# Layer 3's start in a four-layer graph kernel: counts reloaded in pieces, tables made bank by bank

## The edit

- The counts return in 96 pieces of 128 partitions x 256 words, one behind each of the first 96 steps' landed gathers, on SyncE's queue; their place in memory is laid out by partition.
- ScalarE copies the projections out of PSUM, bank by bank, and `a` is stored in four parts; VectorE cuts `tab` bank by bank, each as it is copied.
- VectorE cuts x and makes the one-hot matrices of the first two steps ahead of that; TensorE's first `near2` waits for x's parts and the copies only, the first `target` for all of `tab3`.
- The first three lists of ids are asked for before the second layer's last loop.
- At the end of the second layer the sum with x and bias is begun ahead, the copy out of PSUM goes into the multiply, and the relu into the add behind it.

```diff
--- before.py
+++ after.py
@@ -61,6 +61,9 @@
 RING = 8 * 512 // P
 NAB = 8
 AB = N // NAB
+HALF = NB * AB // 2
+PIECE = HALF // (NIX * GS)
+NPIECE = (NAB - 2) * 2 * NIX * GS
 PAIRS = NB // 2
 TAIL = N - NB * KVOL
 LEFT = P - KVOL
@@ -87,7 +90,7 @@
         x3_dram = nc.dram_tensor("x3_table", (N, C), F32, kind="Internal").ap()
         ids_dram = nc.dram_tensor("step_ids", (NT, IDW), BF16, kind="Internal").ap()
         spill_dram = nc.dram_tensor("xl_rows", (P, NQ, G * C), F32, kind="Internal").ap()
-        adj_dram = nc.dram_tensor("adjacency", (NAB, P, NB * AB), F32, kind="Internal").ap()
+        adj_dram = nc.dram_tensor("adjacency", (P, NAB, NB * AB), F32, kind="Internal").ap()
 
 
         ident = sb("ident", [P, P])
@@ -347,7 +350,7 @@
                 for r in range(LEFT):
                     load(tail[r * NB:(r + 1) * NB, k * AB:(k + 1) * AB], adjB[KVOL + r:KVOL + r + 1, k, :, :],
                          f"tail_in{k // 2}")
-                load(adj_dram[k], adj[:, k * NB * AB:(k + 1) * NB * AB], "adj_spill")
+                load(adj_dram[:, k, :], adj[:, k * NB * AB:(k + 1) * NB * AB], "adj_spill")
 
 
             wait_next("xl_made")
@@ -359,15 +362,20 @@
 
                 load(idx[u][:, :], srcI[:, bass.ds(batch * GS * G, GS * G)], f"{layer}_idx{u}")
 
-            def batches(body, after):
-
-                def turn(t, following):
+            def batches(body, after, beside=None, turns=0):
+
+                def turn(t, following, also=None):
                     for u in range(NIX):
                         for s in range(GS):
                             body((NIX * t + u) * GS + s, s, NIX * t + u)
+                            if also:
+                                also(t, u * GS + s)
                         following(t, u)
-                turn(0, after[0])
-                with sp.Fori(1, NQ // (NIX * GS) - 1) as t:
+                turn(0, after[0], beside)
+                if beside:
+                    with sp.Fori(1, turns) as t:
+                        turn(t, after[0], beside)
+                with sp.Fori(max(turns, 1), NQ // (NIX * GS) - 1) as t:
                     turn(t, after[0])
                 turn(NQ // (NIX * GS) - 1, after[1])
 
@@ -416,18 +424,25 @@
             steps(sp, respill)
 
 
-            wait_next("a_made")
-            load(a_dram.rearrange("(b p) c -> p b c", p=P), split(rows[:, 0:NB * HID], HID), "a_out")
-            sp.wait_ge(S("a_out"), 16)
+            for k in range(4):
+                wait_next("a_made")
+                load(a_dram.rearrange("(b p) c -> p b c", p=P)[:, k * NB // 4:(k + 1) * NB // 4, :],
+                     split(rows[:, k * 512:(k + 1) * 512], HID), "a_out")
+            sp.wait_ge(S("a_out"), 64)
             sp.wait_ge(S("tables_made"), 2)
-            for k in reversed(range(2, NAB)):
-                load(adj[:, k * NB * AB:(k + 1) * NB * AB], adj_dram[k], "adj_in")
+            adj_halves = adj[:, 0:NB * N].rearrange("p (m c) -> p m c", c=HALF)
+            kept_halves = adj_dram.rearrange("p k (f c) -> p (k f) c", c=HALF)
+
+            def reload(t, j):
+                here = slice(j * PIECE, (j + 1) * PIECE)
+                load(adj_halves[:, bass.ds(t + 4, 1), here].rearrange("p o c -> p (o c)"),
+                     kept_halves[:, bass.ds(t + 4, 1), here].rearrange("p o c -> p (o c)"), "adj_in")
             batches(lambda q, s, i: landed("l2", s, i),
-                    (lambda t, u: indices("l2", u, NIX * (t + 1) + u), lambda t, u: None))
+                    (lambda t, u: indices("l2", u, NIX * (t + 1) + u), lambda t, u: None), reload, 2 * (NAB - 2))
             done(sp, "l2_near_ps", NQ)
             sp.wait_ge(S("agg_made"), 1)
             for k in reversed(range(2)):
-                load(adj[:, k * NB * AB:(k + 1) * NB * AB], adj_dram[k], "adj_in0")
+                load(adj[:, k * NB * AB:(k + 1) * NB * AB], adj_dram[:, k, :], "adj_in0")
             for _ in range(3):
                 wait_next("x_made")
             load(x3_dram.rearrange("(b p) c -> p b c", p=P), x[:, :, :], "x3_out")
@@ -436,7 +451,7 @@
             load(x3t[KVOL:P, :, :], x3_dram[NB * KVOL:N, :].rearrange("(r i) c -> r i c", r=LEFT), "x3t_in")
             wait_next("x_made")
             load(out.rearrange("(b p) c -> p b c", p=P), x[:, :, :], "result_out")
-            for name, n in (("result_out", 1), ("ids_out", 2), ("xl_out", 1), ("a_out", 1), ("x3_out", 1),
+            for name, n in (("result_out", 1), ("ids_out", 2), ("xl_out", 1), ("a_out", 4), ("x3_out", 1),
                             ("adj_spill", NAB)):
                 sp.wait_ge(S(name), 16 * n)
 
@@ -497,7 +512,7 @@
             wait_next("steps_made")
             pool.wait_ge(S("xl_out"), 16)
             gather("l1", xl_dram, slim, "l1_z")
-            pool.wait_ge(S("a_out"), 16)
+            pool.wait_ge(S("a_out"), 64)
             gather("l2", a_dram, wide, "l2_z")
 
         @block.tensor
@@ -511,18 +526,19 @@
                     if b % 4 == 3:
                         last.then_inc(S(made), 1)
 
-            def project(dst, lhs, weight, width, name=None, ready=None, start=True, stop=True):
+            def project(dst, lhs, weight, width, name=None, ready=None, start=True, stop=True, bank_done=None):
 
                 for b in range(NB):
                     if ready and b % 4 == 0:
                         wait_next(ready)
                     last = pe.matmul(dst(b), lhs[:, b * P:(b + 1) * P], weight, start=start, stop=stop,
                                      skip_group_check=True)
+                    if bank_done and b % 4 == 3:
+                        last.then_inc(S(bank_done), 1)
                 if name:
                     last.then_inc(S(name), 1)
 
             def zero_sums():
-                wait_next("sums_free")
                 for k in range(4):
                     pe.matmul(ps[:, k, :], zeros[0:1, 0:P], zeros[0:1, :], start=True, stop=True,
                               skip_group_check=True)
@@ -766,6 +782,7 @@
                                         ident[:, :])
                 last.then_inc(S("ex_in"), 1)
             done(pe, "ex_out", NKB - 1)
+            wait_next("sums_free")
             zero_sums()
 
             def step1b(q, s, i):
@@ -791,8 +808,9 @@
 
             wait_next("x_made")
             transpose_nodes(lambda b: x[:, b, :], C, "xT_ps")
-            project(lambda b: acc[:, b * P:(b + 1) * P], xT[0:C, :], w1a[:, :], P, "proj_ps", "xT_made")
-            project(lambda b: top[:, b * P:(b + 1) * P], xT, w1b[:, :], P, "proj_ps")
+            project(lambda b: acc[:, b * P:(b + 1) * P], xT[0:C, :], w1a[:, :], P, ready="xT_made", bank_done="a_ps")
+            project(lambda b: top[:, b * P:(b + 1) * P], xT, w1b[:, :], P, bank_done="tab_ps")
+            pe.wait_ge(S("a_made"), 4)
             zero_sums()
 
             def near2(q, s):
@@ -807,7 +825,8 @@
                 done(pe, "l2_nearT", q)
                 pe.matmul(ga[s % SLOTS][:, FAR * HID:G * HID], atT[s % SLOTS][:, :], w1a[:, :], start=False, stop=True,
                           skip_group_check=True).then_inc(S("l2_ga"), 1)
-            wait_next("tables_made")
+            pe.wait_ge(S("tab_made"), 4)
+            wait_next("xs3_made")
 
             def targets2(q, s, j, places):
 
@@ -818,6 +837,7 @@
 
             near2(0, 0)
             places = bring_places(0, 1)
+            wait_next("tables_made")
             for j in range(G):
                 targets2(0, 0, j, places)
             turn_near2(0, 0)
@@ -855,7 +875,7 @@
             pe.wait_ge(S("x3t_in"), 32)
             for n, quarter in enumerate((1, 2, 3, 0)):
                 if quarter:
-                    pe.wait_ge(S("adj_in"), 16 * (NAB - 2))
+                    pe.wait_ge(S("adj_in"), 16 * NPIECE)
                 else:
                     pe.wait_ge(S("adj_in0"), 32)
                 done(pe, "xT_made_l3", 3)
@@ -986,6 +1006,8 @@
                 act.activation(pay1b[s][:, :, C:C + H1], split(lg[:, bass.ds(q * G * H1, G * H1)], H1), ACT.Copy) \
                     .then_inc(S("l1b_ex"), 1)
             done(act, "ex_out", NKB - 1)
+            for q in range(AHEAD):
+                bring_ids("l2", q, q)
             steps(act, weights1b)
             done(act, "l1b_sum", NQ - 1)
             for k in range(4):
@@ -993,9 +1015,12 @@
             root(st2[:, :], st2[:, :])
             root(st2[:, :], st2[:, :])
             copy_banks(xT, C, "xT_ps", "xT_made")
-
-            for q in range(AHEAD):
-                bring_ids("l2", q, q)
+            for k in range(4):
+                wait_next("a_ps")
+                act.activation(rows[:, k * 512:(k + 1) * 512], ps[:, k, :], ACT.Copy).then_inc(S("a_made"), 1)
+            for k in range(4):
+                wait_next("tab_ps")
+                act.activation(tab[:, k * 512:(k + 1) * 512], ps[:, 4 + k, :], ACT.Copy).then_inc(S("tab_made"), 1)
 
             def relu(q, s, i):
```

(43 more changed lines are left out.)

## What the kernel has to compute

```python
x = _layernorm(x + _L0_gnn_ref(x, ...))
x = _layernorm(x + _L1_gnn_ref(x, ...))
x = _layernorm(x + _L2_gnn_ref(x, ...))
x = _layernorm(x + _L3_gnn_ref(x, ...))

def _L1_gnn_ref(...):           # its end
    out = agg.reshape(N, H * C) + bias
    h = out + x
    hn = (h - mu) * jax.lax.rsqrt(var + LN_EPS) * gamma + beta
    return jax.nn.relu(hn)

def _L2_gnn_ref(hid, W1, b1, W2, b2, src_idx, dst_idx):
    e = jnp.concatenate([hid[src_idx], hid[dst_idx]], axis=1)
    m = jax.nn.relu(e @ W1 + b1) @ W2 + b2
    s = jax.ops.segment_sum(m, dst_idx, num_segments=n_nodes)
    cnt = jax.ops.segment_sum(jnp.ones((m.shape[0],), dtype=m.dtype), dst_idx, num_segments=n_nodes)
    return s / jnp.maximum(cnt, 1.0)[:, None]

def _L3_gnn_ref(x, edge_index, w_neigh, w_self, b_self):
    agg = jax.ops.segment_sum(x[src], dst, num_segments=num_nodes) / degree
    return agg @ w_neigh.T + x @ w_self.T + b_self
```

## Baseline

| | |
|---|---|
| median of 3 runs | 1877.7 us (1874.86 to 1880.48) |
| the profiled execution | 1867.87 us, span 1866.1 us |
| TensorE busy (matmul) | 1449.7 us, 78% |
| VectorE busy | 1317.9 us, 71% |
| GpSimd busy | 823.0 us, 44% |
| ScalarE busy | 398.8 us, 21% |
| mean granted clock of TensorE | 0.869 |
| DMA | 165.74 MB, mean 89 GB/s |

### One profiled run, no edit

How to read it: one execution, slowest core, us unless ns; L and a number is a source line. 1 busy time by engine, 2 the same in 40 slices (tenths; PEclk the granted TensorE clock), 3 DMA queues, 4 the chain that set the end, 5 groups by cost and what they waited for, 6 DMA issues and landing times.

```text
span 1866.1 us, 61349 instructions
## 1 busy us (share of the span) xinstructions
PE 1449.7 (78%) x21095; PEld 1158.9 (62%) x21096; DVE 1317.9 (71%) x2994; ACT 398.8 (21%) x1130; POOL 823.0 (44%) x831
## 2 busy tenths in 40 slices
PE   4465669947777787777733995589999999999786
PEld 2354532336556666566533995479999999999623
DVE  8766655377777787777788998657777777777602
ACT  0255530011111111111122221023333333333200
POOL 0000000037777777777700000447777777777100
PEclk9655569979999889888975998699999999999887
DMA  1000024225555455444510442373333333333310
GB/s 37 0 0 0 0 92 176 101 59 110 111 110 111 108 110 110 103 110 108 112 26 26 139 140 67 134 259 94 94 93 95 93 93 93 93 93 93 127 23 11
DMA packets 208915, 165.74 MB, mean 89 GB/s; under 512 B 120421, under 2 KB 193522, under 8 KB 206837
## 3 DMA queue, kind: packets, MB, share of 16 engines
q1 hardware_dynamic: 142741, 79.62, 14.7%
q0 software_dynamic: 26112, 40.16, 9.9%
q10 hardware_dynamic: 40032, 45.57, 9.3%
HBM read 126.88 MB, written 37.40 MB: 88 GB/s over the span
## 4 chain that ended last, share of the span: by engine, by line
PE 51%; DMA 19%; DVE 16%; issue 7%; POOL 3%; ACT 2%; SPq 1%; DVEq 0%; ACTq 0%; POOLq 0%
PE ps L550 12%; DMA adj<-xl_table,idx 11%; PE ps L841 8%; PE ps L779 6%; DMA xl_rows<-adj 5%; PE ps L539 5%; PE ps L663 3%; PE ps L863 3%; POOL adj L483 3%; DVE low L1223 3%; PE ps L808 3%; PE ps L647 3%; PE ps L673 2%; ACT adj L918 1%; DMA low<-step_ids 1%
## 5 line engine op out<-in xcount | busy, mean ns | idle before, releaser
L483 POOL DMA_INDIRECT adj<-xl_table,idx x408 | 413.7, 1014 | 518.0 <-DMA idx<-srcI 395.5
L483 POOL DMA_INDIRECT adj<-a_table,idx x408 | 404.9, 992 | 395.5 <-DMA a_table<-adj 252.1
L550 PEld LDWEIGHTS ps<-low,adj 128*128 128x128 bf16 x13152 | 482.3, 101 | 93.9 <-issue 41.8
L550 PE MATMUL ps<-low,adj 128*128 128x64 bf16 x13152 | 515.8, 198 | 24.3 <-DVE adj L1275 22.9
L1275 DVE TENSOR_TENSOR adj<-low,adj 128x512 bf16<-128x512 f16 x1104 | 435.5, 415 | 15.5 <-DMA low<-step_ids 15.4
L539 PE MATMUL ps<-low 128*128 x3288 | 438.6, 211 | 0.0
L539 PEld LDWEIGHTS ps<-low 128*128 128x128 bf16 x3288 | 300.2, 101 | 5.0
L841 PE MATMUL ps<-low 128*128 128x128 f32 x1088 | 246.7, 308 | 0.0
L1476 DVE TENSOR_TENSOR low<-ps,adj 128x384 f32<-128x384 f32 x136 | 75.8, 557 | 146.5 <-PE ps L808 146.5
L713 PE MATMUL ps<-web,low 64*128 64x256 f32 x274 | 99.9, 446 | 96.8 <-ACT low L951 87.8
L647 PE MATMUL ps<-low 128*128 128x128 bf16 x768 | 109.0, 295 | 83.0 <-issue 59.7
(11 more groups left out here) (303 smaller groups left out, 1575.5 us busy)
## 6 DMA issues: line engine op xcount, KB each, us to landing
low<-step_ids ACTq DMA_DIRECT2D x278, 160.0 KB
xl_rows<-adj SPq DMA_DIRECT2D x136, 128.0 KB
adj<-xl_rows SPq DMA_DIRECT2D x136, 128.0 KB, 2.1
adjacency<-adj SPq DMA_DIRECT2D x8, 2048.0 KB, 7.4
adj<-adjacency SPq DMA_DIRECT2D x8, 2048.0 KB, 9.9
adj<-xl_table,idx POOLq DMA_INDIRECT x408
adj<-a_table,idx POOLq DMA_INDIRECT x408
adj<-in_edge_attr_dram SPq DMA_DIRECT2D x278, 16.0 KB
```

Of the source, the lines that this page charges most:

```text
L483: pool.indirect_dma_start(dst(r, j), None, table[:, :], bass.IndirectOffsetOnAxis(idx[u][:, r * G + j:r * G + j + 1], 0)) \
L550: last = pe.matmul(kv[s % SLOTS][:, 0:C], ohS[s % SLOTS][:, b, :], table(part, b), start=b == 0 and part == 0, stop=b == NB - 1 and part = ...
```

## Forecast, written ahead of the run

Bound by VectorE until 1202 us, then DMA returning 12 MB of counts. Norm 3, tables some 12 and seven steps 13 sum to 28 us, less 2 for slower clock and late gathers: 1851.5 us, within 1842 to 1861.

## Measured

The kernel now needs 1.5% less time.

The changed kernel takes 1844.44 us (median of 4 runs, 1842.98 to 1850.73) against 1876.41 us for the kernel before beside it; the ratio is 0.9852, 95% interval 0.982 to 0.9884. The profiled execution took 1842.98 us, its span is 1841.2 us.

A forecast was written before the change was run, and what follows sets the result against it.

The forecast's parts named there:

- the stall was DMA's, and worth 13 us: First L550 to eighth: 12 MB of counts make id lists late; seven steps fall from 42.2 to 29 us, 13 back.
- the pieces make no step longer: Third layer's steps: 12 MB over 96 steps add about 34 GB/s to 93, DMA share 0.38, so no longer steps.
- The strongest objection: Steps, no GpSimd slack: pieces delaying gathers or ids 0.4 us a step lose 38 us, near 1888; chance of slower 0.04.
- that of the tables: Gap behind the projections: tables made near 1192 by the old clock, second step's L550 some 12 us earlier.
- some 8 to 9 us: VectorE's cutting of tab: two 2.29 us subtracts, three casts of about half that, starting when the first bank is copied.
- The 3 us of the norm: Norm ahead of the tables: loses a copy and an add, 1.22 and 1.23 us, and a relu; counted as 3 us.
- the prediction added up 28: Whole change: gains of norm 3 us, tables some 12 and the seven steps 13, summed to 28 us.
- took off 2: First steps: 2 us taken off the sum of 28 for their slower clock and for gathers that come late.
- its 26: Whole change: the predicted gain, the sum of 28 us with 2 taken off.
- the 29 us forecast for the seven steps: Steps from first L550 to eighth, counts spread out: about 5.3 us for the first, 3.9 for the others.
- the forecast: Whole kernel: 1851.5 us, within 1842 to 1861; chance of faster 0.93.

## Looking back

### Why the prediction was right

The main cause of the outcome is that the 12 MB of counts no longer return at once as the third layer's steps begin. In the kernel before, VectorE waited 15.4 us in five steps for lists of ids, and the DMA engines were at a share of 0.98 in the first 18 us of the steps; with the return in 96 pieces there is no such wait, and the seven steps from the second to the ninth take 29.0 us instead of 40.8, 11.8 us less. Putting the bulk return alone back into the changed kernel raised the ratio to the kernel before from 0.9852 to 0.9941, 16.7 us, and the same steps to 43.6 us; putting the pieces alone into the kernel before gave 13.9 us, ratio 0.9926 (0.9898 to 0.9954).

Point by point:

- That the stall was DMA's, and worth 13 us, was right: 11.8 us by the two traces, 11.2 with the pieces alone. TensorE's own waits for the one-hot matrices are 8.8 us of it; the other 3.0 are the same 498 matmuls at a lower granted clock (busy 31.87 us at 0.87, where the changed kernel has 28.86 at 0.94). The lists are asked for on another queue than the counts, and still came late. The Trainium skill, "DMA: Bandwidth & Descriptors", section "Issuing engines are not separate DMA queues", says that DMAs started by ScalarE, SyncE or GpSimd run on the same 16 DMA engines and interleave; the late lists of the bulk return agree with it (17.6 us of waits when it was put back). The layout of the counts in memory changed with the pieces, and no run had one without the other; but the last 4 MB, which both kernels bring back in two transfers of 2 MB behind the steps, fill the engines with either layout (share 1.00 and 430 GB/s before, 1.01 and 427 after), so the new layout by itself is not likely to have made room.
- That the pieces make no step longer was right: from the ninth step to the last, 499.88 us before and 499.88 after, while the DMA rate rose from 92 to 115 GB/s in that stretch. The strongest objection, that the pieces would cost 0.4 us a step for want of slack on GpSimd, did not come about.
- The term mis-sized is that of the tables: the second step's first matmuls were to begin some 12 us earlier, and began 10.0 us earlier, both counted from the norm's end. The prediction put tab's cutting at "some 8 to 9 us" from the first bank's copy on. Cut by bank it is 20 instructions in the place of 5 and took 11.8 us (1177.72 to 1189.48); a kernel that cut it whole behind the last copy took 8.5 us and had the table as early, 20.4 us behind the norm's end against 21.0. So banks gave nothing; what gave 8.0 of the 10.0 us is the work taken out of the gap: putting x's cutting and the first one-hots back behind tab moved the second step 8.0 us later and the time 8.6 us up by the ratios, whose intervals just overlap. The other 2.0 were there with that work put back too; tab is finished 20.8 us behind the norm's end in that kernel and 22.1 in the kernel before. No run had ScalarE's copies alone, so how these 2.0 divide is not shown.
- Why the banks lose: a subtract of 128x512 takes 0.69 us and one of 128x2048 2.29, a cast 0.43 and 1.23. Four of the small ones cost 0.47 (subtract) or 0.49 us (cast) more than the large one, for two subtracts and three casts an estimated 2.4 of the 3.3 us; the rest is in the pauses between more instructions and in single ones that took longer. The Trainium skill, "VectorE: DVE Perf Modes", section "The TRN2 errata", gives (N + 151) / 0.96 ns for an fp32 add of two tensors, 691 and 2291 ns for N of 512 and 2048; the trace's subtracts agree.
- The 3 us of the norm were 3.5: TensorE waits for it 25.77 us before and 22.30 after. No run had this part alone, but the wait is 25.77 and 25.78 us in the two traces without it and 22.29 to 22.31 in the five with it.
- The three gains make 25.3 us where the prediction added up 28. It then took off 2 for the slower clock of the first steps and for late gathers. That its 26 lies so near to 25.3 is luck in that term: the 29 us forecast for the seven steps, which were met, held the slow first step already, and in these steps VectorE and TensorE show no wait for gathered rows.
- The traces add up: 1.6 us ahead of the norm, where little was changed and the scatter is larger than that, 3.5, 10.0 and 11.8 gained, and 2.0 lost behind the last step, 24.9 us between the spans 1866.1 and 1841.2. The 2.0 are hardly the change's: the projection behind the steps met the lower clock, 6.93 us in the place of 3.83, and a kernel that differs from the changed one only in cutting tab whole took 3.68 there and 117.8 us from the last step to the end, as the kernel before (117.9).

The last point can be read in the timelines of TensorE, of the kernel before and then of the changed one:

```profile
1757.44 3.83 PE L519 MATMUL ps<-w,low 128*128 128x64 f32 x32
```

```profile
1729.41 6.93 PE L534 MATMUL ps<-w,low 128*128 128x64 f32 x32
```

The medians moved by 32.0 us, the traces by 24.9; the measured 1844.44 us lie 7 us below the forecast and near the lower end of its range. The kernel before scatters, from 1862.78 to 1884.9 us in 25 runs with a median of 1872.36, and its first four runs lay above that. The ratio's interval, 0.982 to 0.9884 of 1872.4, is 22 to 34 us and holds the predicted 26 and the traced 24.9. The place of the scatter shows too: the transposes of x, ahead of the third layer, begin between 1168.5 us in the changed kernel and 1182.8 in the one with 12 transfers, whose code is the same up to there. Of these 14.3 us, 12.4 lie in the second layer's gathers, from the start of the first to that of the last: 535.1 and 547.5 us. Why they differ is not known.

### What to carry to other kernels

A bulk transfer that is needed late should not be started in one go where a loop with small, timely transfers begins: spread over the loop it cost nothing here (499.88 us before and after), at once it cost 11.8. For the lists the pieces need not be so fine, as 12 transfers of 1 MB left no waits on them either; that kernel was still 9.7 us slower than the changed one by the ratios, for reasons that are open in part, so it is not shown that coarse pieces are as good. And where an engine is the last before a loop, first move out of its gap what doesn't depend on the gap's input (8.0 us here); cutting its remaining work finer starts it earlier but makes it longer, 3.3 us for 2.8 here.

### What the runs showed of the hardware

The granted clock of TensorE in one and the same stretch differs from execution to execution. Behind the 22.3 us in which TensorE waits for the norm, the projections ran at full clock in the changed kernel, and at half of it (1.2 of 2.4 GHz) in the kernel with 12 transfers, all 14 us long, although TensorE was busy throughout: 3.9 and 3.8 us in one, 7.19 twice in the other. The code up to there is the same in both. The changed kernel with the bulk return met the half clock there too, again 7.19 us twice; the other four kernels ran at 0.98 to 1.00. The windows of the changed kernel and of the one with 12 transfers (stretch, length, busy us and count of TensorE, its weight loads, VectorE, ScalarE and GpSimd, granted clock, DMA share, GB/s):

```profile
1172.00:1180.00 8.00, 8.00 (x67) 7.56 (x67) 7.01 (x18) 5.00 (x9) 0.19 (x1) 0.99 0.47 131
```

```profile
1186.00:1200.00 14.00, 14.00 (x64) 13.45 (x63) 8.69 (x21) 4.95 (x9) 2.15 (x3) 0.50 0.28 80
```
